# Part stores on ScalarE's DMA queue, value products of two steps in one group, norm rows turned tile by tile

### What does this kernel compute?

```python
x = x + L0_attn_a(layernorm(x))      # mha
x = x + L0_ffn(layernorm(x))         # 32 experts, top 6
x = x + L0_attn_b(layernorm(x))      # shifted positions
x = x + L0_ffn(layernorm(x))
x = x + L1_attn_a(layernorm(x))      # mqa: one key head, one value head
x = x + L1_ffn(layernorm(x))         # mla attention, then 8 experts
x = x + L1_attn_b(layernorm(x))      # differential
x = x + L1_ffn(layernorm(x))
# each small attention, per head:
scores = q @ k.T / sqrt(16);  scores = where(causal, scores, -inf)
out = softmax(scores) @ v
```

### Which lines change?

The early part stores of `mha` and `mqa` are issued on ScalarE after its last part, and the late ones at the start of ScalarE's attention program. The ring `e` grows from 4 to 8 items, and value products are issued for two steps (four items) at every other step; the waits for the second step stand between its products and the first's. In the norms, each tile is turned as its rows arrive, with one empty product after each tile but the last of a half, and the leading empty products fall from 25 to 10, or to 20 where the statistics are not made yet.

```diff
-BUSY_NORM, BUSY_EXPERTS = 25, 25
+BUSY_NORM, BUSY_EXPERTS = 10, 25
...
+    made_before = k.bn_made
...
-            keep_busy(k, BUSY_NORM)
-
-            for half in range(2):
+            keep_busy(k, BUSY_NORM if made_before else 2 * BUSY_NORM)
+
+            for i in range(NT):
+                pe.wait_ge(rows.sem, rows.at(i + 1))
                 for c in range(C):
-                    for j in range(4):
-                        i = 4 * half + j
-                        pe.wait_ge(rows.sem, rows.at(i + 1))
-                        last = nc.tensor.transpose(k.ps[:, 2 * half + c, j * P:(j + 1) * P],
-                                                   scaled[:, i, c * P:(c + 1) * P], k.ident[:])
-                    last.then_inc(turned.sem, 1)
+                    last = nc.tensor.transpose(k.ps[:, 2 * (i // 4) + c, i % 4 * P:(i % 4 + 1) * P],
+                                               scaled[:, i, c * P:(c + 1) * P], k.ident[:])
+                    if i % 4 == 3:
+                        last.then_inc(turned.sem, 1)
+                if i % 4 < 3:
+                    keep_busy(k, 1)
...
-                for n in range(1 if kind == "mqa" else 2):
-                    for j in range(3):
-                        parts_of.store(sp, units[n][0], units[n][1], j, stored)
...
+                for n in range(1 if kind == "mqa" else 2):
+                    for j in range(3):
+                        wait_part(act, n, j)
+                        parts_of.store(act, units[n][0], units[n][1], j, stored)
...
-    pairs, ring, e_ring, ahead = H // 2, 3, 4, 2
+    pairs, ring, e_ring, ahead = H // 2, 3, 8, 2
...
-        order.append(("values", (g, g + 1)))
+        if g // ahead % 2 == 0:
+            order.append(("values", tuple(range(max(g - ahead, 0), g + ahead))))
+        elif g + ahead == N:
+            order.append(("values", (g, g + 1)))
...
                 for g in items:
-                    if g in diagonals:
-                        pe.wait_ge(masked.sem, masked.at(masks_up_to(g)))
-                    else:
-                        pe.wait_ge(e_ready.sem, e_ready.at(g + 1))
-                    if g in half_starts and half_starts[g] in copied_before:
-                        pe.wait_ge(copied.sem, copied.at(copied_before[half_starts[g]]))
-                for g in items:
+                    if g % ahead == 0:
+                        for both in (g, g + 1):
+                            if both in diagonals:
+                                pe.wait_ge(masked.sem, masked.at(masks_up_to(both)))
+                            else:
+                                pe.wait_ge(e_ready.sem, e_ready.at(both + 1))
+                            if both in half_starts and half_starts[both] in copied_before:
+                                pe.wait_ge(copied.sem, copied.at(copied_before[half_starts[both]]))
...
+            for side, c in late:
+                for j in range(3):
+                    parts_of.store(act, side, c, j, late_stored)
...
-                for side, c in late:
-                    for j in range(3):
-                        parts_of.store(sp, side, c, j, late_stored)
```

### Where does the old version spend its time?

One profiled execution on the slowest core, in us unless ns is written; L12 is line 12 of the kernel. 1 busy time (PEld: TensorE's weight loads), 2 busy tenths in 40 slices (PEclk: granted clock), 3 DMA queues, 4 the chain that ended last, 5 costly groups with the idle time before them and its releaser, 6 DMA issues. The chain is left out here.

```text
span 2716.9 us, 36833 instructions
## 1 busy us (share of the span) xinstructions
PE 2486.5 (92%) x12374; PEld 1547.2 (57%) x12374; DVE 1517.4 (56%) x3985; ACT 1045.8 (38%) x2058; POOL 741.1 (27%) x1046
## 2 busy tenths in 40 slices
PE   6999899889899999899969988999999999988999
PEld 3235677544788885677732342355666666753355
DVE  5857333476566667433358548645535363547744
ACT  2563122222444443222225724721445363633721
POOL 2223677500000001577612332300112120231300
PEclk8999999999999999999988998999999999988999
DMA  4321675610000001355531122111000000013101
GB/s 135 103 71 58 179 206 162 193 47 27 17 13 13 13 13 51 93 164 164 170 115 41 19 81 67 35 28 45 27 9 18 8 18 8 1 58 81 42 24 45
DMA packets 98985, 180.79 MB, mean 67 GB/s; under 512 B 27825, under 2 KB 52929, under 8 KB 98171
## 3 DMA queue, kind: packets, MB, share of 16 engines
q1 hardware_dynamic: 76634, 121.09, 15.2%
q0 software_dynamic: 18432, 44.11, 5.6%
q10 hardware_dynamic: 3744, 13.37, 1.3%
HBM read 132.38 MB, written 52.43 MB: 68 GB/s over the span
## 5 line engine op out<-in xcount | busy, mean ns | idle before, releaser
L983 ACT ACTIVATE e<-ps 128x1024 f32<-128x1024 f32 (+3 forms) x384 | 294.3, 809 | 197.1 <-PE ps L888 196.1
L868 PE MATMUL ps<-ks,qs 96*128 96x512 bf16 (+3 forms) x768 | 245.6, 356 | 31.0 <-PEq L108 9.8
L1001 DVE CUSTOM_DVE_ANT_0 ps<-ps,mask 128x128 f32<-128x128 f32 (+3 forms) x512 | 244.7, 507 | 46.3 <-PE ps L868 44.6
L1561 PE MATMUL ps<-expert_w_in,xt 128*128 128x352 f32 x768 | 243.4, 467 | 0.0
L1522 POOL DMA_INDIRECT scratch_expert_out<-y,to_row x192 | 193.3, 1007 | 99.4 <-issue 53.1
L888 PE MATMUL ps<-qs,ks 99*128 99x512 bf16 (+3 forms) x768 | 200.1, 331 | 14.7 <-DMA qs<-neg 8.6
L1198 POOL DMA_INDIRECT rows<-scratch_expert_in,from_row x192 | 186.1, 969 | 78.1 <-issue 44.8
L847 POOL TENSOR_SCALAR_AFFINE_SELECT e<-e 128x256 f32<-128x256 f32 x256 | 104.4, 414 | 357.0 <-ACT e L983 354.8
L868 PEld LDWEIGHTS ps<-ks,qs 96*128 96x128 bf16 x768 | 71.1, 99 | 213.1 <-DVE raw L1001 71.7
L1003 DVE TENSOR_REDUCE raw<-ps 128x1 f32<-128x512 f32 x256 | 176.1, 688 | 27.1 <-PE ps L868 27.1
L907 PE MATMUL ps<-e,v 128*17 128x512 f32 (+3 forms) x1536 | 180.9, 498 | 4.5 <-POOL e L847 2.6
(11 more groups left out here) (292 smaller groups left out, 4685.7 us busy)
## 6 DMA issues: line engine op xcount, KB each, us to landing
expert_w_in<-in_expert_w_in SPq DMA_DIRECT2D x64, 352.0 KB, 4.2
scratch_expert_out<-zero ACTq DMA_DIRECT2D x24, 512.0 KB, 4.7
expert_w_out<-in_expert_w_out SPq DMA_DIRECT2D x64, 176.0 KB
choices<-scratch_expert_out SPq DMA_DIRECT2D x10, 1024.0 KB, 5.6
qs<-scratch_q_parts SPq DMA_DIRECT2D x145, 64.0 KB, 2.2
scratch_q_parts<-q SPq DMA_DIRECT2D x24, 256.0 KB
scratch_k_parts<-k SPq DMA_DIRECT2D x18, 256.0 KB
w<-in_diff_w SPq DMA_DIRECT2D x4, 1027.0 KB, 4.8
```

What stands on the lines that cost most here:

```text
L868: nc.tensor.matmul(ps[:, at:at + w], qs[0:ROWS, h * T + i * P:h * T + (i + 1) * P], keys, start=True, stop=True).then_inc(ready.sem, 1)
L983: nc.scalar.activation(e[:, g % e_ring, :, 0:w], k.ps[:, bank:bank + 2, 0:w], ACT.Exp).then_inc(e_ready.sem, 1)
L1001: nc.vector.tensor_tensor_reduce(bank, bank, mask[:, BANK - w:BANK], 1.0, -3.0e38, ALU.add, ALU.max, best).then_inc(freed.sem, 1)
L1561: last = nc.tensor.matmul(k.ps[:, s, 0:2 * F0], xt[:, u, c, s * P:(s + 1) * P], w[:, :, c, :], start=c == 0, stop=c == C - 1)
```

### How long did it take before?

| what | value |
|---|---|
| time, median of 3 runs | 2718.97 us (2716.79 to 2730.37) |
| the profiled execution's own time | 2718.71 us |
| its span | 2716.9 us |
| TensorE busy | 2486.5 us (92%) |
| VectorE busy | 1517.4 us (56%) |
| ScalarE busy | 1045.8 us (38%) |
| value products (L907), 1536 | 180.9 us busy |
| score pieces on VectorE (L1001, L1003), 512 and 256 | 244.7 and 176.1 us busy |
| exponentials (L983), 384 | 294.3 us busy |
| empty products (L144), 650 | 116.4 us busy |

### Did it help?

Change in run time: +1.1%.

The kernel after takes 2754.31 us (median of 4 runs, 2747.08 to 2760.39), the kernel before in the same rounds 2723.70 us: a ratio of 1.0112, 95% interval 1.0093 to 1.0132. It became slower by about 30 us. The profiled executions have spans of 2752.5 us and, before, 2716.9, so the two traces lie 35.6 us apart, somewhat more than the medians.

A forecast was written before the change was run, and what follows sets the result against it. TensorE was taken to set the steady turn's pace, VectorE little more than a tenth behind. Stores 10 + 4, value products 6 and norms 8 summed to 28 us saved, giving 2691 us, between 2665 and 2713.

The forecast's parts named there:

- the grouping as a gain of 6 us: Value products, four attentions: some 23 groups fewer in each would save 18 us; with VectorE on three buffered pieces, 6 counted.
- the rival: Steady turn, later-copy experiment: ScalarE held up at its copy delays exponentials and scores; turn falls to 14.5 us or less.
- 0.20 us per group is fixed: Value products: on a line through eight of 128 columns (0.41 us) and of 512 (1.05), each group's fixed cost.
- The stores: 14 us forecast: Both store series leave SyncE's path on ScalarE's idle queue: about 10 us in first attention, 4 with shared keys.
- The norms: 8 us forecast: Empty products, 15 fewer at six norms and 5 fewer at four: worth up to 23 us, 8 counted.
- TensorE paces the steady turn with VectorE close behind: Small attention's 14.52 us steady turn: TensorE busy 13.82 us, VectorE 12.54, ScalarE 10.34.
- the strongest way to the other side: Bursts starve VectorE over 1 us in each of 32 turns, clock falls after norms: about 2735 us; slower given 0.09.

### Why was the prediction wrong?

The forecast was 2691 us, faster by 28; measured were 2754, slower by 30. **The main cause is the grouping of the value products of two steps: with that alone undone, stores and norms left as changed, the kernel took 2725.4 us, the same as the kernel before (ratio 1.0009, 0.9997 to 1.002).** The prediction counted the grouping as a gain of 6 us (18 from fewer groups, less 12 for a starved VectorE); that is the step that failed, and in its place the grouping costs 29 us.

**Where two pairs of heads do not run side by side, grouping puts in series what had overlapped.** In the first and last six items of each attention only one pair is at work, and there a half of the output ends in the middle of a group. With single steps in those items alone the kernel took 2735.0 us: 19.4 of the 29 us are there. The postponed products had filled TensorE's waits for exponentials. At the end of the first attention TensorE, without them, waited 0.29, 0.88 and 0.30 us, the granted clock went from 1.00 to a mean of 0.55 (mostly the lower level, 1.2 GHz), the products took 3.34 us instead of 1.90, and the next ones then waited 0.78 us, until ScalarE had copied the ended half. In the last stretch of each of the four attentions the clock was low for a while, which it was in none of the kernel before, but not always after these waits; what share of the loss is the clock's and what the order's was not separated by a run. The prediction had nothing of this: it took one steady turn for the whole stage.

**In the steady turn, VectorE ran dry during the long groups.** VectorE takes its score pieces from three PSUM banks, which TensorE cannot refill while it is at a group. The turn went from 14.52 to 14.96 us, 10.7 us over four attentions, about what is left of the loss with single steps at the ends (10.5 us between the medians, a ratio of 1.0044). The prediction named this, and gave it a size that still left a gain. VectorE's timeline in the kernel after shows it dry behind each long group:

```profile
111.47 0.70 DVE L1011 CUSTOM_DVE_ANT_0 ps<-ps,mask 128x512 f32<-128x512 f32 x1 [1.03 <-PE ps L874]
...
117.35 0.69 DVE L1013 TENSOR_REDUCE raw<-ps 128x1 f32<-128x512 f32 x1 [1.12 <-PE ps L874]
```

and between the groups TensorE, with the same pieces now crowded into less time, is held up by VectorE:

```profile
114.54 0.39 PE L874 MATMUL ps<-ks,qs 96*128 96x512 bf16 x1 [0.31 <-DVE raw L1011]
...
122.09 0.39 PE L874 MATMUL ps<-ks,qs 96*128 96x512 bf16 x1 [0.36 <-DVE raw L1011]
```

These two waits, 0.67 us, are more than the 0.16 us by which TensorE's busy time in a turn fell. With VectorE's row maxima all cut to half their columns, the turn is 13.92 us grouped and 13.90 step by step: the surplus hangs on VectorE (in three of the four attentions; in the first it stayed). That more buffers would do the same was not tried. ScalarE's wait before its copies, the rival, was taken away by a later copy, and the turn stayed at 15.0 to 15.3 us.

**"0.20 us per group is fixed" was right and did not count.** Three groups less in a turn made the value products 0.58 us shorter (5.03 to 4.45 in a turn's rows), but none of it showed in the turn, not even with the row maxima cut to half. There TensorE stands idle for 0.78 us of a grouped turn against 0.41 step by step; what makes the difference was not settled.

**The stores: 14 us forecast, no gain that shows in the time.** The prediction was that both series of stores, issued on ScalarE's queue, leave SyncE's path, and with them TensorE's 5.37 us at the stage's barrier and most of its 7.20 us for the moved maxima. The step that failed is that the early stores leave the path. The barrier did open sooner (43.9 us against 45.8), but the early stores now run beside SyncE's placement of the first pair's keys, which the first products need. SyncE took 7.16 us instead of 3.75 to issue the last six of these placements, and the last of them landed at about 46.6 us, where it had landed at 41.2 (about 5.5 us from issue to landing, against 2.0), so that TensorE waits 6.58 us for the keys instead. The Trainium skill, in "Trainium Kernel Development and Optimization" (Key Constraints), says that DMAs from several queues run on the same 16 DMA engines and that issuing from several engines saves only issue time; the trace agrees, and shows that even the issue time on the other queue grew. The late stores did leave the path: SyncE began to stack the next pair at 48.19 us instead of 52.87, and the first move of maxima came 3.2 us sooner after its norm's start (51.07 to 47.88). In the attention with shared keys, where the wait of 4.38 us at the barrier became one of 5.33 us for the keys, that move came 1.7 us later (36.06 to 37.74). No run had the stores changed alone; with stores and norms changed and the grouping undone, the kernel took the same time as before.

**The norms: 8 us forecast, nothing in the trace.** The prediction was that 110 fewer empty products are worth up to 23 us, of which 8 are left. Over all ten norms, from the first empty product to the next stage's first product, the trace has 91.7 us before and after. Seven became shorter, by 0.2 to 1.2 us: the one before the first expert stage went from 8.01 to 6.78 us, as thought, but the one before `mqa` only from 8.22 to 7.98. In that one the turns behind the short series ran at a mean granted clock of 0.62, where they had run at 1.00:

```profile
1393.28 1.91 PE L295 MATMUL ps<-ident,xn 128*128 128x128 f32 x16
```

```profile
1395.69 0.63 PE L294 MATMUL ps<-ident,xn 128*128 128x128 f32 x2
```

(before, sixteen turns; after, the first two). The norms of the two latent attentions lost, from 12.17 to 13.82 and from 14.24 to 15.51 us. They wait for VectorE's rows in any case, so that fewer empty products only lengthen that wait, from 2.28 to 5.99 us in the first and from 5.77 to 6.45 in the second. Behind it TensorE in the second turns at a granted clock of 0.53 (0.50 before), and the empty product after each tile makes a tile cost about 0.69 us, where the rows come every 0.27 (eight in 2.19 us) and the sixteen turns without empty products had taken 3.83.

What held: TensorE paces the steady turn with VectorE close behind, and the strongest way to the other side was the longer groups. That way was priced at 2735 us, with the starving of VectorE and a lower clock after the norms as its parts. Both showed, though the norms came out no longer in all; the loss in the first and last stretches of the attentions, the larger part, was not in it.

### What carries over to other kernels?

Grouping work on an in-order engine saves its switches, but its neighbours must live through the longer burst on what they have buffered; compare the burst with that, in time, before counting the saving. Look at the first and last stretch of a pipelined stage by themselves: work that seems to be overhead there may be what fills the waits and separates dependent pieces, and the clock may fall without it. And before transfers are moved to another queue to shorten a wait, look at which transfers they will then run beside, and whether the next instruction needs those.

### What did the runs show that was not expected?

The granted clock fell inside a stage that is otherwise at 1.00, after waits of 0.29, 0.88 and 0.30 us close together, and made eight products of 512 columns cost 3.34 us instead of 1.90; yet after the same waits in another attention it stayed at 1.00. Two queues that issued at the same time slowed each other's issues: six placements took 7.16 us instead of 3.75, and the six early stores beside them 7.85 us instead of 5.14. And halving VectorE's row maxima alone, in the step by step form, took the turn from 14.52 to 13.90 us, though VectorE was busy only 12.54 us of it.
